# One token block's transpose moved from TensorE to a trip through DRAM and VectorE, and the next block's statistics moved up

## The edit

Expert 1's inner norm moves on ScalarE from step f = 2 of expert 0 to step n = 13 of batch 3, and is written in grouped order. Its two groups of four PE transposes are left out. In their place the norm is stored to DRAM, loaded as blocks by four DMAs, and turned by two VectorE transposes in steps f = 1 and f = 2 of expert 0. Expert 2's statistics move on VectorE from f = 3 to f = 0, ahead of the statistics of batch 3's first half; its factors move on GpSimd from the end of expert 0's list to the place behind `finish(B - 1, 0)`. The counts of the waits follow.

```diff
--- before.py
+++ after.py
@@ -186,7 +186,7 @@
 
         def by_blocks(e):
 
-            return not (isinstance(e, int) and e < 2)
+            return not is_first(e)
 
         def turned_tile(e, k):
 
@@ -478,7 +478,7 @@
                 sp.dma_start(inners_v, l5[:, :, :]).then_inc(l5_stored, 16)
 
             def load_l5(e):
-                wait_apart(sp, (x0_loaded, 16), (l5_stored, 16 * (e - 1)))
+                wait_apart(sp, (x0_loaded, 16), (l5_stored, 16 * e))
                 for j in range(NQD):
                     sp.dma_start(l5[Q * j:Q * (j + 1), :, :].rearrange("r t (i c) -> r (t i) c", c=2 * Q),
                                  inners_q[j]).then_inc(l5_loaded, 16)
@@ -526,8 +526,10 @@
             sp.wait_ge(qk_done, 16 * B)
             sp.dma_start(w2_raw[:, :, :], w2_v[0]).then_inc(w2_loaded, 16)
             sp.dma_start(nw_raw[:, :, :], nw.rearrange("(k p) n -> p k n", p=P)).then_inc(nw_loaded, 16)
+            store_l5(1)
             store_ratio(1)
             load_w1(1)
+            load_l5(1)
             load_ratio(1)
             load_x(2)
             store_half(0)
@@ -783,13 +785,14 @@
                     w2_low(e, 0)
                     w2_low(e, 1)
                     finish(B - 1, 0)
+                    factors(e + 2)
                 if isinstance(e, int) and e == 1:
                     finish(B - 1, 1)
                 w2_low(e, 2)
                 if first:
                     rates(B - 1, 1)
                 w2_low(e, 3)
-                if ahead:
+                if ahead and not first:
                     factors(e + 2)
                 if not first:
                     result_rate(e - 1)
@@ -1056,6 +1059,8 @@
                         if n == 13:
                             turned(0, 0)
                             turned(0, 1)
+                        if n == 13:
+                            inner(1)
                     if not ahead:
                         continue
                     if n == 8:
@@ -1079,10 +1084,7 @@
 
             def inner_start(e):
                 act.wait_ge(e4_ready, e + 1)
-                if isinstance(e, int) and e == 2:
-                    act.wait_ge(etr_done, 2 * e)
-                else:
-                    act.wait_ge(l5_turned, 2 * e - 4)
+                act.wait_ge(l5_turned, 2 * e - 2)
                 inner_tiles(e, 0)
 
             def inner(e):
@@ -1097,7 +1099,7 @@
             def turned(e, k):
 
                 if by_blocks(e):
-                    act.wait_ge(l5_turned, 2 * e + k - 3)
+                    act.wait_ge(l5_turned, 2 * e + k - 1)
                 else:
                     act.wait_ge(etr_done, 2 * e + k + 1)
                 act.wait_ge(attn_done, 2 * e)
@@ -1171,8 +1173,6 @@
                         if not first:
                             w1_high(e, 3)
                     if f == 2:
-                        if first:
-                            inner(e + 1)
                         w2_high(e, 3)
                     if f == 3 and first:
                         act.wait_ge(nw_loaded, 16)
@@ -1600,7 +1600,7 @@
 
             def turn_blocks(e, k):
 
-                dve.wait_ge(l5_loaded, 16 * NQD * (e - 1))
+                dve.wait_ge(l5_loaded, 16 * NQD * e)
                 dve.wait_ge(xa_ready, 2 * e)
                 nc.vector.transpose(xa[:, k, :].rearrange("p (m r) -> p m r", r=Q), blocks(l5, k)
                                     ).then_inc(l5_turned, 1)
@@ -1670,6 +1670,7 @@
                         xa_sum(e + 1, 0)
                     h_low(e, f)
                     if f == 0 and first:
+                        xstats(e + 2)
                         astats(B - 1, 0)
                     if f == 1 and first:
                         last_anorm(0)
@@ -1677,13 +1678,13 @@
                         xstats(e + 2)
                     if f == 1 and not first:
                         w1_low(e, 2)
-                    if f == 1 and not first and not last:
+                    if f == 1 and not last:
                         turn_blocks(e + 1, 0)
                     if f == 2 and first:
                         residual(B - 1, 1, 0)
                         residual(B - 1, 1, 1)
                         astats(B - 1, 1)
-                    if f == 2 and not first and not last:
+                    if f == 2 and not last:
                         turn_blocks(e + 1, 1)
                     if f == 2 and not first:
                         w1_low(e, 3)
@@ -1708,7 +1709,6 @@
                         l5_low(e + 1, 1)
                         x4_turned(e + 1, 0)
                     if f == 3 and first:
-                        xstats(e + 2)
                         l5_low(e + 1, 0)
                         x4_turned(e + 1, 0)
                     if f == 4 and first:
@@ -2200,10 +2200,6 @@
                         projection(B - 1, 1, 1)
                     if f >= 2:
                         down(e, f - 2)
-                    if f == 3 and first:
-                        pe.wait_ge(a_ready, 4 * B)
-                        turn(e + 1, 0)
-                        turn(e + 1, 1)
                 if last:
                     down_final(e)
                     pe.wait_ge(g_biased, 2 * (NX - 1))
```

## What the kernel has to compute

```python
# attention layer, per batch (B, T, H = 4, 1024, 256)
xn = layernorm(layernorm(x)) * ln_w + ln_b
u, v, base = split(silu(xn @ uv_w.T + uv_b))
q, k = rope(base * gamma + beta)
kernel = square(relu(q @ k.T / SQRT_S + bias))
a = (u * (kernel @ v)) @ o_w.T + o_b + layernorm(x)
x = x + layernorm(a)
# expert layer, 8 experts of 512 tokens each
n = layernorm(x)                                   # outer norm
x_attn = (layernorm(n) * ln_g + ln_b) @ attn_w + attn_b + n   # inner norm
h = gelu(x_attn @ w1[e] + b1[e])                   # 256 -> 1024
y = h @ w2[e] + b2[e]                              # 1024 -> 256
out = x + layernorm(gelu(y @ next_w + next_b))
```

## Where the time went without the edit

| | |
|---|---|
| median time | 607.65 us |
| profiled execution, its own time | 607.11 us |
| its span | 605.3 us |
| PE busy | 596.2 us (99%) |
| DVE busy | 516.0 us (85%) |
| ACT busy | 390.3 us (64%) |
| POOL busy | 298.5 us (49%) |
| mean granted clock of TensorE | 0.999 |

### Its profile

How to read it: one execution, slowest core, us unless ns; L and a number is a source line. 1 busy time by engine, 2 the same in 40 slices (tenths; PEclk the granted TensorE clock), 3 DMA queues, 4 the chain that set the end, 5 groups by cost and what they waited for, 6 DMA issues and landing times.

```text
span 605.3 us, 9573 instructions
## 1 busy us (share of the span) xinstructions
PE 596.2 (99%) x2904; PEld 500.3 (83%) x2904; DVE 516.0 (85%) x921; ACT 390.3 (64%) x674; POOL 298.5 (49%) x354
## 2 busy tenths in 40 slices
PE   8999999999999999999999999999999999999996
PEld 8877888878888888888878888888888888888885
DVE  5989977997987997987898878889998989887865
ACT  5983556583556583556585434788796977879663
POOL 5862625864405864405866020749364646453432
PEclk9999999999999999999999999999999999999999
DMA  8202432012322002332006205266856557475403
GB/s 273 65 1 70 106 70 70 0 35 70 106 70 70 2 23 81 104 69 69 0 15 194 54 0 174 70 191 186 215 174 156 176 154 225 122 219 151 152 1 105
DMA packets 73858, 61.90 MB, mean 102 GB/s; under 512 B 28896, under 2 KB 69600, under 8 KB 73824
## 3 DMA queue, kind: packets, MB, share of 16 engines
q1 hardware_dynamic: 72976, 60.42, 34.0%
q10 hardware_dynamic: 848, 1.06, 0.7%
HBM read 46.39 MB, written 15.09 MB: 102 GB/s over the span
## 4 chain that ended last, share of the span: by engine, by line
PE 87%; DVE 7%; issue 2%; ACT 2%; DVEq 0%; POOL 0%; ACTq 0%; POOLq 0%
PE A L61 14%; PE A L62 13%; PE A L63 13%; PE W L61 9%; PE W L63 9%; PE W L62 9%; PE A L2094 4%; PE A L2093 4%; PE A L2098 4%; DVE W L1441 1%; PE A L2104 1%; PE A L2103 1%; PE A L2107 1%; PE W L2150 1%; PE A L1846 1%
## 5 line engine op out<-in xcount | busy, mean ns | idle before, releaser
L933 ACT ACTIVATE kn_hi<-W 128x512 fp32r<-128x512 f32 x64 | 38.3, 598 | 106.8 <-DVE W L1441 103.3
L61 PE MATMUL A<-kn_hi,v_lo 128*128 128x512 f32 x256 | 100.2, 392 | 0.6 <-ACT u L956 0.2
L63 PE MATMUL A<-kn_hi,v_hi 128*128 128x512 f32 x256 | 99.7, 390 | 0.0
L62 PE MATMUL A<-kn_lo,v_hi 128*128 128x512 f32 x256 | 99.7, 390 | 0.0
L778 POOL TENSOR_TENSOR w_lo<-w_raw,w_hi 128x512 fp32r<-128x512 f32 x32 | 45.5, 1425 | 58.8 <-ACT w_hi L1152 58.8
L1636 DVE TENSOR_TENSOR h_lo<-h,h_hi 128x512 fp32r<-128x512 f32 x64 | 52.3, 817 | 11.7 <-ACT h L1126 11.1
L1125 ACT ACTIVATE h_hi<-A,b1c 128x512 fp32r<-128x512 f32 x64 | 43.8, 684 | 24.0 <-PE A L63 23.8
L61 PEld LDWEIGHTS A<-kn_hi,v_lo 128*128 128x128 f32 x256 | 48.0, 188 | 13.1 <-issue 1.6
L63 PEld LDWEIGHTS A<-kn_hi,v_hi 128*128 128x128 f32 x256 | 48.0, 188 | 10.1
L62 PEld LDWEIGHTS A<-kn_lo,v_hi 128*128 128x128 f32 x256 | 48.1, 188 | 9.8
L1436 DVE SCALAR_TENSOR_TENSOR kt<-W,bias 128x512 f32<-128x512 f32 x64 | 43.6, 682 | 12.0 <-PE W L63 12.0
(11 more groups left out here) (273 smaller groups left out, 1747.3 us busy)
## 6 DMA issues: line engine op xcount, KB each, us to landing
w_raw<-in_w SPq DMA_DIRECT2D x16, 1024.0 KB, 6.6
xres<-in_x SPq DMA_DIRECT2D x8, 512.0 KB, 3.6
x_dram<-xres SPq DMA_DIRECT2D x8, 512.0 KB, 3.0
xf<-x_dram SPq DMA_DIRECT2D x16, 256.0 KB, 5.5
xr<-x_dram SPq DMA_DIRECT2D x16, 256.0 KB, 7.8
out<-xr SPq DMA_DIRECT2D x14, 256.0 KB, 3.4
xin<-in_x SPq DMA_DIRECT2D x3, 1024.0 KB, 5.4
hats_dram<-xhat SPq DMA_DIRECT2D x6, 512.0 KB, 3.3
```

The source lines that it names most:

```text
L61: nc.tensor.matmul(out, w_lo, x_hi, start=start, stop=False)
L62: nc.tensor.matmul(out, w_hi, x_lo, start=False, stop=False)
L63: return nc.tensor.matmul(out, w_hi, x_hi, start=False, stop=stop)
```

## Measured

New time over old: 1.0175, so slower.

The changed kernel takes 618.61 us, the median of four runs (616.65 to 620.62), against 607.65 us before. The ratio is 1.0175, with a 95% interval of 1.016 to 1.0189. The forecast was 613.3 us with an upper bound of 616.8 us, so the direction was right and the size too small: 11.0 us came where 5.7 were forecast.

The account below looks back on a forecast made before the run. PE was taken as the limit. Delays of 2.2 plus 4 to 6 us, with about 1.1 us to spare, made the last up product 5.1 to 7.1 us late, transposes' gain included: 613.3 us, range 609.4 to 616.8.

Parts of the forecast that it names:

- the trip through DRAM: Expert 1's inner norm on ScalarE, the DRAM passage and the VectorE transposes lie beside PE and fit there, at no cost.
- first term: Expert 2's statistics on VectorE, 1.8 us plus data perhaps half a microsecond late, delay GpSimd's rates in expert 0: 2.2 us.
- The two waits: In expert 0, PE waits some 2 us before the first down product; the last up product comes 5.1 to 7.1 us late.
- The eight transposes: Leaving out these PE operations, between 388.12 and 388.91, gives back about 0.8 us, counted inside the sum.
- the first wait: PE stands some 2 us before expert 0's first down product, for w2's low part; inside the sum, not added.
- the second chain: Factors, second-half rates, ScalarE's norm, sixth hidden tile, last up product: moves by 2.2 plus 4 to 6 us.
- The factors' term: Expert 2's factors on GpSimd, ahead of the second half's rates, delay them by 4 to 6 us.
- to spare: The path to expert 0's last up product, begun at 397.19 before, had about 1.1 us of slack.

## Afterwards

### Why the forecast had the direction but not the size

**The main cause.** Expert 2's statistics (on VectorE) and factors (on GpSimd) were placed in program order ahead of the work for the norms of batch 3's first and second half, for which PE's next products wait, and each engine goes through its own list in order. With both put back, and the trip through DRAM kept, the kernel took 609.89 us instead of 618.61. With the factors alone put back it took 614.35 us. So at the medians the 11.0 us divide into 4.3 us for the factors, 4.5 us for the statistics in front, and 2.1 us for the trip. This division is by the order in which parts were put back; the waits lie in one chain and are not independent.

**What failed.** The forecast had the two moves and their chain right and the sum too small. The step that failed is its first term, the time by which the statistics in front would delay GpSimd's rates: it was put at 2.2 us, with half a microsecond for the wait for their data, and measured 5.0 us, with 2.9 us for that wait. Two more costs were put at nothing: the slower clock behind a wait (2.8 us in the trace) and the trip through DRAM (2.9 us before its saving of 0.8 us). These figures come from different runs and partly hold the same time, so they do not add up to the 11.0 us.

**The two waits were forecast where they came.** The prediction said that VectorE's statistics would delay GpSimd's rates, these the low part of w2, and that PE would wait there; and that the factors would then delay the second half's rates, ScalarE's norm, the sixth hidden tile and the last up product. In the trace PE waits at these two places, 4.5 us for the low part of w2 and 4.1 us for the hidden tile. The eight transposes gave back their 0.8 us, also as forecast. It was also right that the first wait lies inside the second chain. With the tokens' load queued earlier the first wait shrank from 4.5 to 1.7 us and the last up product came 3.5 us earlier (403.61 instead of 407.06), at the pace of the chain on VectorE, GpSimd and ScalarE; PE still waited 4.6 us for it.

**The first term was sized at 2.2 us and was 5.0 us.** The rates started at 385.47 instead of 380.51. The statistics cost 1.8 us, as forecast. The rest is the wait for their data, which the prediction put at half a microsecond and which was 2.86 us, and 0.3 us by which VectorE came to this place later in this execution. The error was in reading the DMA queue: the sync engine, which issues the loads, waits for the trip's own store to land before it issues the loads of the trip. That store was issued at 365.25, between the loads of weights, and landed 8.3 us later:

```profile
365.25 0.37 SPq L478 DMA_DIRECT2D inners_dram<-l  x1
...
373.62 1.92 SPq L483 DMA_DIRECT2D l<-inners_dram  x4
375.65 0.58 SPq L474 DMA_DIRECT2D ratio_row<-ratios  x1
376.27 0.94 SPq L466 DMA_DIRECT2D xf<-x_dram  x2
```

The first column is the start of the issue. The tokens stood behind all of them, were issued at 376.27, and let VectorE start at 381.70, 2.86 us after it was free. With their load queued first, at 366.61, VectorE did not wait. The Trainium skill, "DMA: Bandwidth & Descriptors", section "Queues, rings and completion order", says that a DMA's semaphore increment lands only after every earlier write of the same DMA engine. The 8.3 us of this store, issued while 1.25 MB of weights were still on their way (landed at about 369.5 and 372.0), agree with it. They would agree as well with transfers that only share the bandwidth, as 290 to 386 GB/s moved between 365 and 373 us; no run here takes those loads away.

**The factors' term, 4 to 6 us, held:** they ran from 394.13 to 399.23, 5.1 us. But the rates behind them took 3.3 us (400.43 to 403.75) where they had taken 2.2 us: the power in them was 1.84 us long instead of 1.02, and the operation before it 0.53 us instead of 0.20. VectorE's operations on two SBUF operands ran beside both, the product from 401.54 to 402.60; that they caused it here is taken over from the run with one operand changed, told below. In all the second half's norm started 10.9 us late. Less 1.0 us to spare (the forecast said 1.1), the last up product was 9.9 us late, against 5.1 to 7.1 us forecast.

**What was left out is the clock.** The prediction let PE go on at full speed after a wait. After the 4.1 us of standing still, 13 matmuls started 0.43 us apart instead of 0.23, about 2.8 us in all, and the granted clock (the 1.00 or 0.50 in these rows of windows) fell to half, 1.2 GHz of 2.4:

```profile
402.00:404.00 2.00, 0.97 (x5) 0.47 (x3) 0.60 (x1) 0.21 (x1) 1.92 (x3) 1.00 0.00 0
...
408.00:410.00 2.00, 2.00 (x6) 1.53 (x5) 1.63 (x4) 1.66 (x4) 0.00 (x0) 0.50 0.89 293
```

PE stands still from 403 us on in the first row's stretch, and is busy all through the second row's at half speed. By the end of expert 0 the changed kernel was 12.7 us behind in the trace, 9.9 from the chain and the rest from the clock. Another 0.8 us came later, in steps of 0.4 to 0.5 us at the first products of experts 4 and 6; the step at expert 6 stands in all five traces with the trip and in neither of the two made from the kernel before, and its cause is open. When the wait was filled with 16 matmuls that nobody reads, the same products ran at 0.23 us, and the profiled span was 2.9 us shorter. The median fell by only 1.0 us, with intervals that overlap: that the clock falls is shown, and what it costs at the medians is not settled. The Trainium skill, "TensorE: Matmul & The Clock Gate", section "What's actually happening", describes a gate that passes all or half of the clock pulses, by how busy the array has lately been. The trace agrees: full level before the wait, half behind it, and full again while the products go on.

**The trip was called free, and is not.** The prediction said that the inner norm, the trip and the two VectorE transposes lie beside PE, and that leaving out the PE transposes gives back 0.8 us. Alone, with statistics and factors where they were before, the trip made the kernel 2.1 us slower, so it costs about 2.9 us. What it changed besides is an operand: PE transposes leave the turned norm in PSUM, VectorE transposes leave it in SBUF, and the product with the ratio row then reads two SBUF operands. With that one operand changed in the kernel before, and nothing else, it became 1.3 us slower (609.5 against 608.16 us), GpSimd's 0.20 us operation beside the product took 1.05 us, and PE waited 1.3 us. With two VectorE transposes added instead, whose result nobody waited for, it took 608.23 us, no difference. The trace with the trip alone has more that these two runs do not have: ScalarE waited 0.4 us for the second VectorE transpose, and PE lost about 0.7 us in the last steps of expert 0 and 0.4 us at the first products of expert 6. No run takes these apart, so the other 1.6 us of the trip's cost are located in part, and their cause is not shown. The Trainium skill, "VectorE: DVE Perf Modes", section "Two Vector instructions with no wait between them", says that an instruction with two SBUF inputs reads the second through an interface shared with GpSimd. The runs agree: with both inputs in SBUF the GpSimd operation beside the product waited for it, and with one in PSUM it did not.

### What to carry to other kernels

Before an operation is moved up in an engine's list, look at what stands behind it and which engine waits for that: here 1.8 us of statistics, the 2.9 us that they waited for their data and 5.1 us of factors, put in front of work whose result PE needed about a microsecond later at most, made most of 9.9 us. Ask of every moved operation when its data land, down to the queue entries in front of its load, and add the clock that PE loses if it stands still for some microseconds. A transpose moved from TensorE to VectorE also moves its result from PSUM to SBUF, and a VectorE operation that reads it next beside a second SBUF operand may then hold up GpSimd, as the product with the ratio row did here (0.20 us became 1.05).

### What the runs showed of the hardware that was not expected

- A VectorE product of 128x512 with both inputs in SBUF held a GpSimd operation of 0.20 us for its whole 1.05 us, and stretched a power from 1.01 to 1.74 us; with one input in PSUM the GpSimd operation beside it stayed at 0.20 us.
- After 4.1 us without work TensorE went on at 1.2 GHz for 13 matmuls, after a like wait of 4.6 us in another run for 7, and after the first wait, 4.5 us, for about 8. Behind shorter waits, 1.7 us with the tokens' load queued earlier and 1.6 us with the trip alone, no matmul was that slow. Filled with matmuls, the 4.1 us wait cost no clock.
